# Looking up the first pair of embedding fields by one-hot matmuls in the opening of a DLRM tower

## The chip, the cores and the metric

One core of one Trainium2 chip runs the kernel in one launch. The metric is the device time of one execution in microseconds, median of three runs. A core has TensorE (PE; its weight loads are shown as PEld), VectorE (DVE), ScalarE (ACT), GpSimd (POOL) and SyncE (SP), and 16 DMA engines.

## The reference

A batch of 1024 rows has 32 categorical fields. Field f is looked up in its own table of 1,000 to 125,000 rows of 64 floats. All 496 pairs of fields meet in a bilinear form, and three dense layers follow; everything is float32:

```python
e = jnp.stack([tbl_0[ids[:, 0]], ..., tbl_31[ids[:, 31]]], axis=1)      # (1024, 32, 64)
rows, cols = np.triu_indices(32, k=1)
p, q = e[:, rows, :], e[:, cols, :]
pij = jnp.einsum('bpe,dpe,bpd->bp', p, kernel, q)                        # kernel (64, 496, 64)
z = pij @ W.T + b                                                        # 256 columns
h = jnp.concatenate([z, dense_ctx], axis=1)
h = jnp.maximum(h @ W_top1 + b_top1, 0.0)
h = jnp.maximum(h @ W_top2 + b_top2, 0.0)
y = h @ W_top3
```

Fields 30 and 31, the pair that the change is about, have tables of 1,000 rows each.

## The kernel before

The batch is worked on in four pieces of 256 rows (`PIECES`, `WIDTH`). Two neighbouring fields make a pair (16 of them, `FPAIRS`, numbered 0 to 15), two pairs make a quad. Pairs come in the order 15, 14, ..., 0 (`PAIR_ORDER`).

POOL gathers (`gathered`, L420 on): for each piece and pair four indirect DMAs, two fields times two tiles of 128 rows, with the rows' numbers from `ids_sb`. It goes through all 64 pairs in the order of `GATHERS`, in 16 cells, and waits only for a cell to come free. When its 256 gathers are done, it adds pairs of product buffers ("folds", L439) for the groups from number 98 on; DVE does some earlier folds (L527).

TensorE turns a gathered pair by transposes (`take`, L627) into a bank pair of PSUM: 128 rows (two fields of 64) by 256 columns. ACT copies it to `pairs_sb` (`copy_take`). In piece 0 each take has one pair, and the take of an even pair also makes the quad, by four more transposes of every other column, which ACT copies to `quads_sb`; in the other pieces SP moves quads by eight DMAs from `pairs_sb` (`move_quads`, L389).

A step (64 a piece) multiplies the embeddings of pairs by kernel blocks on TensorE (L760, 4 calls, each shown as two instructions), into one of three bank pairs; DVE multiplies the result by the second fields (L558 for quads, L564 to L570 for the inner steps) into `products`. Every two groups of two steps, TensorE sums the products with selector columns into `row_sums` (L663, L678; `reduce`); the sum of a folded group waits for its fold. Step 0 is pair 13 with the quad of pairs 14 and 15, step 1 pair 12 with it, steps 2 and 3 are inner steps of pairs 12 to 15, step 4 and 5 belong to pair 11, 6 and 7 to pair 10, 8 to 10 to pair 9, 11 to 13 to pair 8, 14 and 15 are inner steps. Takes of piece 0 stand before the step that needs them or one earlier: pair 12 before step 1, pair 11 before step 4, pair 10 before 5, pair 9 before 7, pair 8 before 10.

The bank pairs are handed round in the order written down in `FILLS`; the wait for one is that of the fill three before it. In the opening TensorE first makes the two halves of the head's weights (`w_rows` times `w_top1`, L623), takes pair 15, makes the head's bias (L614), and goes on with pair 14. ACT's queue has the copies in the same order. SP loads ids, `w_top1`, `w_rows`, biases, the identity, and then the kernel stream, 256 KB a load for two steps, in eight slots: loads 1 to 7 wait for pairs 15 to 9 of piece 0 to be gathered, later ones for their slot.

Of the kernel before, what the change touches and what calls it, by code (L numbers as in the profile page):

```python
# [4 lines left out]
EMB = 64  # L5
FIELDS = 32
BATCH = 1024
P = 128
# [22 lines left out]
TILES_A_PIECE = WIDTH // P  # L31

# [124 lines left out]
for _piece in range(PIECES):  # L157
    _count = 1 if _piece == 0 else BANK_COLS // WIDTH
    TAKES += [(_piece, sorted(PAIR_ORDER[at:at + _count])) for at in range(0, FPAIRS, _count)]
TAKE_OF_PAIR = {(piece, m): k for k, (piece, pairs) in enumerate(TAKES) for m in pairs}  # L160
# [5 lines left out]
for _k, (_piece, _pairs) in enumerate(TAKES):  # L166
    _first = min(first_step(_piece, m) for m in _pairs)
    if _piece == 0:
        if _k > 0:
            TAKES_BEFORE_STEP.setdefault(_first - (_k > 4), []).append(_k)  # L170
# [5 lines left out]
FILLS = [("weights", 0), ("weights", 1), ("take", 0)]  # L176
FILL_OF_STEP, FILL_OF_TAKE = [], {0: 2}
# [36 lines left out]
def completes_quad(pairs):  # L214

    return pairs[0] % 2 == 0 and pairs[0] > 0
# [7 lines left out]

def pair_index(i, j):
# [4 lines left out]
def dlrm_tower(nc, ids, tables, kernel_stream, w_rows, w_top1, b_rec, b_top1,  # L230
# [5 lines left out]
    with ExitStack() as ctx:  # L236
# [24 lines left out]
        identity_sb = sb("identity_sb", [P, P])  # L261
        pair_selector = sb("pair_selector", [P, 62])
# [12 lines left out]
        y_row = [layer[0:1, (H1_TILES + H2_TILES) * HALF:(H1_TILES + H2_TILES + 1) * HALF] for layer in layers]  # L275

# [18 lines left out]
        head_bias_ready = sem("head_bias_ready")  # L295
        quad_taken = sem("quad_taken")
        quads_moved = [sem(f"quads_moved{i}") for i in range(QUADS // QUADS_A_TAKE)]
# [52 lines left out]
        def _(sp):  # L350
# [31 lines left out]
            sp.dma_start(identity_sb[:, :], identity).then_inc(identity_loaded, 16)  # L382
            load_kernels(0)
            for load in range(1, KERNEL_SLOTS):

                sp.wait_ge(pair_gathered[load - 1], 16 * 2 * TILES_A_PIECE)
                load_kernels(load)
# [33 lines left out]
        def _(pool):  # L421
            pool.wait_ge(ids_loaded, 16)
            for n, (piece, m) in enumerate(GATHERS):
                cell = n % GATHER_CELLS
# [17 lines left out]
        def _(act):  # L442
# [25 lines left out]

            copy_weights(0, 0)
            copy_weights(1, 1)  # L470
            copy_take(0)
            for k in range(len(STEPS)):
# [43 lines left out]
        def _(dve):  # L516
# [11 lines left out]

            nc.vector.memset(pair_selector[:, :], 0.0)
# [12 lines left out]
            for k, (piece, g, i, units) in enumerate(STEPS):  # L542
# [9 lines left out]
                if kind == "quad":  # L552
                    if piece == 0:
                        dve.wait_ge(quad_taken, QUADS - n)
# [32 lines left out]
        def _(pe):  # L587
            matmul = nc.tensor.matmul

            def wait_bank_pair(k):  # L590
# [7 lines left out]
                elif kind == "take":  # L598
                    piece, pairs = TAKES[FILLS[before][1]]
                    pe.wait_ge(take_copied, fills_of_kind("take", before))  # L600
                    if piece == 0 and completes_quad(pairs):
                        pe.wait_ge(quad_taken, QUADS - pairs[0] // 2)
# [23 lines left out]

            def take(k):  # L627
# [228 lines left out]
```

## Time and profile before

| | us |
|---|---|
| median of 3 runs | 444.75 |
| lowest, highest | 444.70, 445.31 |
| the profiled execution | 444.44 |
| its span, first to last instruction | 442.6 |
| TensorE busy in it | 419.3 |
| DVE, POOL busy | 319.9, 311.4 |

Times in rows of the trace count from the start of the span. A row of the timeline has the start, the length from the first to the last of the merged instructions, the engine, the line of the kernel, the operation, the tensors, the count, and in brackets the idle time ahead of it and what ended that. A long row may hold several instructions with gaps between them.

### The profile page before, as it was taken

To read this page: it belongs to the slowest core of one execution; us is meant where nothing else is said; L and a number is where in the kernel's file an instruction comes from. 1 tells how busy PE (TensorE), PEld (TensorE's weight loads), DVE (VectorE), ACT (ScalarE), POOL (GpSimd) and SP (SyncE) were. 2 spreads that over 40 slices of the span, in tenths; PEclk is the share of its full clock that TensorE was granted. 3 is DMA by queue.
4 is the path that set the end of the run, shared out by engine and by line. 5 is a ranking of instruction groups with operands and counts; after the bars stand their busy time and mean duration, and the time that the engine had idled before them with its cause. 6 is when DMAs were issued, how large, how long until landed. Compare 5 with 4: busy or idle time off the path is not lost.

```text
span 442.6 us, 9401 instructions
## 1 busy us (share of the span) xinstructions
PE 419.3 (95%) x4012; PEld 281.7 (64%) x4012; DVE 319.9 (72%) x303; ACT 38.8 (9%) x68; POOL 311.4 (70%) x287
## 2 busy tenths in 40 slices
PE   3877899999999899999999999999999999999997
PEld 1555577676777676776766667676776777664442
DVE  1046577778789889898897989899899989970000
ACT  1311011010000000000100010101000000001213
POOL 5777777777777777777777777777789999940000
PEclk9969999999999999999999999999999999999999
DMA  5234454344456454644654555454563354000000
GB/s 164 85 74 147 122 147 133 97 122 122 102 159 173 126 147 124 166 123 131 161 166 106 161 130 165 120 166 122 146 176 106 104 136 125 25 1 1 0 1 0
DMA packets 36349, 50.74 MB, mean 115 GB/s; under 512 B 8370, under 2 KB 15282, under 8 KB 36308
## 3 DMA queue, kind: packets, MB, share of 16 engines
q1 hardware_dynamic: 28116, 41.74, 31.8%
q0 software_dynamic: 8192, 8.40, 9.7%
q8 instruction: 32, 0.52, 0.5%
q14 instruction: 9, 0.07, 0.1%
HBM read 43.82 MB, written 0.00 MB: 99 GB/s over the span
## 4 chain that ended last, share of the span: by engine, by line
PE 80%; POOL 9%; issue 4%; DVE 4%; DMA 1%; SPq 1%; ACT 0%; DVEq 0%; POOLq 0%; ACTq 0%
PE banks L760 46%; PE row_sums L663 18%; POOL gathered L432 7%; PE banks L710 6%; PE banks L637 3%; PE banks L721 3%; PE row_sums L678 2%; DVE products L558 2%; POOL products L439 1%; DMA gathered<-in_tbl,ids_sb 1%; DVE products L527 1%; DVE products L570 1%; DVE products L564 1%; SPq L400 1%; DMA ids_sb<-in_ids 0%
## 5 line engine op out<-in xcount | busy, mean ns | idle before, releaser
L432 POOL DMA_INDIRECT gathered<-in_tbl,ids_sb x256 | 248.3, 970 | 80.3 <-issue 73.1
L558 DVE TENSOR_TENSOR products<-banks,quads_sb 128x1024 f32<-128x1024 f32 x224 | 260.1, 1216 | 55.5 <-PE banks L760 42.3
L760 PE MATMUL banks<-pairs_sb,kernels 64*128 64x256 f32 x2048 | 248.4, 390 | 2.6 <-ACT pairs_sb L456 1.4
L760 PEld LDWEIGHTS banks<-pairs_sb,kernels 64*128 64x128 f32 x2048 | 192.1, 189 | 56.2 <-issue 27.3
L663 PE MATMUL row_sums<-products,quad_selector 128*32 128x256 f32 x1456 | 91.2, 383 | 0.9 <-POOL products L439 0.9
L439 POOL TENSOR_TENSOR products<-products 128x1024 f32<-128x1024 f32 x27 | 62.9, 2363 | 7.3 <-DVE products L558 7.2
L663 PEld LDWEIGHTS row_sums<-products,quad_selector 128*32 128x32 f32 x1456 | 41.1, 109 | 40.4 <-DVE products L558 10.3
L456 ACT ACTIVATE pairs_sb<-banks 128x256 f32<-128x256 f32 (+1 forms) x28 | 18.4, 658 | 187.3 <-PE banks L637 156.5
L637 PE MATMUL banks<-identity_sb,gathered 128*128 128x128 f32 x128 | 20.1, 286 | 9.5 <-DMA gathered<-in_tbl,ids_sb 7.5
L710 PE MATMUL banks<-sums,w_head 128*128 128x512 f32 x64 | 27.9, 594 | 0.0
L637 PEld LDWEIGHTS banks<-identity_sb,gathered 128*128 128x128 f32 x128 | 13.7, 142 | 19.8 <-issue 13.7
L583 DVE COPY quads_sb<-banks 1x128 f32<-1x128 f32 x2 | 0.6, 288 | 29.4 <-PE banks L733 29.4
L710 PEld LDWEIGHTS banks<-sums,w_head 128*128 128x128 f32 x64 | 12.1, 190 | 15.1 <-issue 15.1
L564 DVE TENSOR_TENSOR products<-banks,pairs_sb 128x1024 f32<-128x1024 f32 x16 | 19.4, 1213 | 1.5 <-PE banks L760 1.5
L466 ACT ACTIVATE sums<-row_sums 128x256 f32<-128x256 f32 x12 | 4.6, 383 | 157.1 <-PE row_sums L663 157.1
L527 DVE TENSOR_TENSOR products<-products 128x1024 f32<-128x1024 f32 x15 | 18.2, 1216 | 0.0
L623 PE MATMUL banks<-quads_sb 128*128 128x512 f32 x16 | 8.7, 708 | 7.2 <-DMA quads_sb<-in_w_rows 7.2
L678 PE MATMUL row_sums<-products,pair_selector 128*32 128x256 f32 x192 | 14.3, 381 | 0.0
L568 DVE TENSOR_TENSOR products<-banks,pairs_sb 64x512 f32<-64x512 f32 x16 | 11.1, 694 | 4.2 <-PE banks L760 3.8
L521 DVE TENSOR_TENSOR sums<-row_sums,sums 128x256 f32<-128x256 f32 x4 | 1.7, 419 | 13.8 <-PE row_sums L663 13.8
L540 DVE TENSOR_TENSOR b_head<-row_sums,b_top_sb 128x4 f32<-128x4 f32 x1 | 0.2, 161 | 15.3 <-PE row_sums L614 15.3
L570 DVE TENSOR_TENSOR products<-banks,pairs_sb 64x512 f32<-64x512 f32 x16 | 10.9, 682 | 0.2
(33 smaller groups left out, 63.8 us busy)
## 6 DMA issues: line engine op xcount, KB each, us to landing
kernels<-in_kernel_stream SPq DMA_DIRECT2D x128, 256.0 KB, 2.7
quads_sb<-pairs_sb SPq DMA_DIRECT2D x96, 64.0 KB
gathered<-in_tbl,ids_sb POOLq DMA_INDIRECT x256, 3.2
quads_sb<-in_w_top SPq DMA_DIRECT2D x1, 512.0 KB, 4.5
quads_sb<-in_w_rows SPq DMA_DIRECT2D x1, 512.0 KB, 5.5
w_top_sb<-in_w_top SPq DMA_DIRECT2D x1, 512.0 KB
ids_sb<-in_ids SPq DMA_DIRECT2D x1, 128.0 KB, 2.1
identity_sb<-in_identity SPq DMA_DIRECT2D x1, 64.0 KB, 4.5
```

Of the source, the lines that this page charges most:

```text
L432: nc.gpsimd.indirect_dma_start(gathered[:, cell // 2, t, cell % 2, EMB * odd:EMB * (odd + 1)], None, tables[field], bass.IndirectOffsetOnA ...
L439: nc.gpsimd.tensor_tensor(first, first, second, ALU.add).then_inc(group_folded["pool"], 1)
L456: nc.scalar.activation(pairs_sb[:, home, pairs[0]:pairs[-1] + 1, :], flat_bank_pair(FILL_OF_TAKE[k])[:, 0:count * WIDTH].rearrange("p (m w ...
L527: nc.vector.tensor_tensor(first, first, second, ALU.add).then_inc(group_folded["dve"], 1)
L558: nc.vector.tensor_tensor(quad_products(piece, g)[:, :, i, :, :], inner[:, :, :, :], second.to_broadcast([P, 2, 2, WIDTH]), ALU.mult).then ...
L564: nc.vector.tensor_tensor(made, inner[:, :, :, :], second.to_broadcast([P, 2, 2, WIDTH]), ALU.mult).then_inc(product_ready, 1)
L570: nc.vector.tensor_tensor(made[0:EMB], inner[0:EMB, :, 1, :], pairs_sb[0:EMB, home, n:last_n + 1:last_n - n, :], ALU.mult).then_inc(produc ...
L637: last = nc.tensor.transpose(flat_bank_pair(fill)[:, at:at + P], gathered[:, cell // 2, t, cell % 2, :], identity_sb[:, :])
L663: last = matmul(sums_bank(tile)[32 * s:32 * s + 32, :], columns, quad_tile(piece, g, part, s), start=tile < ROW_TILES - 1 and position == ...
L678: last = matmul(sums_bank(ROW_TILES - 1)[32 * s:32 * s + 32, :], pair_selector[:, 30 - row:62 - row], inner_products(piece, g, step - GROU ...
L710: last = matmul(bank_pair(fill)[:, i, :], w_head[:, tile, P * t:P * (t + 1)], sums[:, tile, half_columns(half)], start=tile == 0, stop=til ...
L760: last = matmul(bank_pair(FILL_OF_STEP[k])[:, chunk, WIDTH * i:WIDTH * (i + 1)], kernels[rows, load % KERNEL_SLOTS, at:at + P], pairs_sb[r ...
```

## The change

Pair 15 of piece 0 is no longer gathered. Its two fields' ids are broadcast over 125 partitions, and DVE compares them with row numbers, eight comparisons a field, which gives one-hot rows [125, 8, 256] for each field; the two tables lie in SBUF as [125, 8, 64]. TensorE multiplies them (`look_up`, 8 parts times 2 fields), field 30 into the upper 64 rows of the bank pair, field 31 into the lower ones. The ids, the row numbers, the identity and the tables are loaded by ACT's queue. The quad of pairs 14 and 15 in piece 0 is moved by eight DMAs of SP, in place of transposes and a copy. Pair 14 is taken first, then pair 15 looked up, then the second half of the head's weights is made. Loads 1 to 7 wait for pairs 14 to 8.

```diff
+LOOKED_UP = (0, PAIR_ORDER[0])
+ONE_HOT_ROWS = 1000
+ONE_HOT_PARTS = 8
+ONE_HOT_P = ONE_HOT_ROWS // ONE_HOT_PARTS
...
+TAKES[0:2] = [TAKES[1], TAKES[0]]
...
-        if _k > 0:
+        if _k > 1:
             TAKES_BEFORE_STEP.setdefault(_first - (_k > 4), []).append(_k)
...
-FILLS = [("weights", 0), ("weights", 1), ("take", 0)]
-FILL_OF_STEP, FILL_OF_TAKE = [], {0: 2}
+FILLS = [("weights", 0), ("take", 0), ("take", 1), ("weights", 1)]
+FILL_OF_STEP, FILL_OF_TAKE = [], {0: 1, 1: 2}
...
 def completes_quad(pairs):
-    return pairs[0] % 2 == 0 and pairs[0] > 0
+    return pairs[0] % 2 == 0 and 0 < pairs[0] < FPAIRS - 2
...
+        flat_products = products[0:ONE_HOT_P, :, :].rearrange("p b c -> p (b c)")
+        one_hot = flat_products[:, 0:2 * ONE_HOT_PARTS * WIDTH].rearrange("p (f k w) -> p f k w", f=2, w=WIDTH)
...
-            sp.dma_start(identity_sb[:, :], identity).then_inc(identity_loaded, 16)
             load_kernels(0)
+
+            for take in range(2):
+                m = TAKES[take][1][0]
+                sp.wait_ge(take_copied, take + 1)
+                for place, field in enumerate(QUAD_FIELDS):
+                    if field // 2 == m % 2:
+                        for part in range(2):
+                            first = EMB * (field % 2)
+                            sp.dma_start(quads_sb[SPLIT * place:SPLIT * (place + 1), 0, QUADS - 1, part, :],
+                                         pairs_sb[first + part:first + EMB:2, 0, m, :]).then_inc(first_quad_moved, 16)
             for load in range(1, KERNEL_SLOTS):
-                sp.wait_ge(pair_gathered[load - 1], 16 * 2 * TILES_A_PIECE)
+                sp.wait_ge(pair_gathered[load], 16 * 2 * TILES_A_PIECE)
                 load_kernels(load)
...
             for n, (piece, m) in enumerate(GATHERS):
+                if (piece, m) == LOOKED_UP:
+                    continue
...
+            for f in range(2):
+                field = 2 * LOOKED_UP[1] + f
+                nc.scalar.dma_start(lookup_ids[:, f, :],
+                                    ids_t[field:field + 1, 0:WIDTH].to_broadcast([ONE_HOT_P, WIDTH])
+                                    ).then_inc(lookup_rows_loaded, 16)
+            nc.scalar.dma_start(one_hot_row_sb[0:ONE_HOT_P, :], one_hot_row).then_inc(lookup_rows_loaded, 16)
+            nc.scalar.dma_start(identity_sb[:, :], identity).then_inc(identity_loaded, 16)
+            for f in range(2):
+                nc.scalar.dma_start(lookup_tables[:, f, :, :], tables[2 * LOOKED_UP[1] + f].rearrange(
+                    "(p k) e -> p k e", k=ONE_HOT_PARTS)).then_inc(lookup_tables_loaded, 16)
+
             copy_weights(0, 0)
-            copy_weights(1, 1)
             copy_take(0)
+            copy_take(1)
+            copy_weights(1, 3)
...
+            dve.wait_ge(lookup_rows_loaded, 16 * 3)
+            for part in range(ONE_HOT_PARTS):
+                for f in range(2):
+                    last = nc.vector.tensor_scalar(one_hot[:, f, part, :], lookup_ids[:, f, :],
+                                                   one_hot_row_sb[0:ONE_HOT_P, part:part + 1], None, ALU.is_equal)
+                last.then_inc(one_hot_made, 1)
             nc.vector.memset(pair_selector[:, :], 0.0)
...
-                    if piece == 0:
-                        dve.wait_ge(quad_taken, QUADS - n)
+                    if piece == 0 and n == QUADS - 1:
+                        dve.wait_ge(first_quad_moved, 16 * 8)
+                    elif piece == 0:
+                        dve.wait_ge(quad_taken, QUADS - 1 - n)
...
+            def look_up(k):
+                fill = FILL_OF_TAKE[k]
+                wait_bank_pair(fill)
+                pe.wait_ge(lookup_tables_loaded, 16 * 2)
+                for part in range(ONE_HOT_PARTS):
+                    pe.wait_ge(one_hot_made, part + 1)
+                    for f in range(2):
+                        last = matmul(bank_pair(fill)[EMB * f:EMB * (f + 1), 0, 0:WIDTH], lookup_tables[:, f, part, :],
+                                      one_hot[:, f, part, :], start=part == 0, stop=part == ONE_HOT_PARTS - 1,
+                                      tile_position=(0, EMB * f))
+                last.then_inc(filled, 1)
...
             make_head_weights(0, 0)
-            make_head_weights(1, 1)
             pe.wait_ge(identity_loaded, 16)
             take(0)
+            look_up(1)
+            make_head_weights(1, 3)
             make_head_bias()
```

The one-hot rows, the tables and the ids lie in the space of `products`, which DVE's first product overwrites later. On the host the ids are also given transposed (`ids_t`), and the row numbers as a small array.

## Rows read from the trace of the kernel before

**Rows 1.** The page: busy time of TensorE, and its busy tenths in 40 slices.

```profile
PE 419.3 (95%) x4012; PEld 281.7 (64%) x4012; DVE 319.9 (72%) x303; ACT 38.8 (9%) x68; POOL 311.4 (70%) x287
...
PE   3877899999999899999999999999999999999997
```

**Rows 2.** The chain that ended last, in order of time: start, length, what.

```profile
3.07 1.09 POOL gathered L432
...
41.92 4.07 DMA gathered<-in_tbl,ids_sb
...
48.08 1.86 PE row_sums L663 x32
49.94 3.65 PE banks L760 x32
...
324.37 0.94 POOL gathered L432
```

**Rows 3.** Who waited for whom: total, times, longest.

```profile
PE banks L637 <- DMA gathered<-in_tbl,ids_sb: 7.5, 5, 3.4
```

**Rows 4.** Timeline, around the first folds of POOL.

```profile
329.16 18.59 POOL L439 TENSOR_TENSOR products<-products 128x1024 f32<-128x1024 f32 x8
...
333.89 0.64 PE L663 MATMUL row_sums<-products,quad_selector 128*32 128x256 f32 x8 [0.87 <-POOL products L439]
```

**Rows 5.** The page's groups: POOL's gathers; busy, mean ns, idle before them.

```profile
L432 POOL DMA_INDIRECT gathered<-in_tbl,ids_sb x256 | 248.3, 970 | 80.3 <-issue 73.1
```

**Rows 6.** Timeline of the opening.

```profile
7.22 8.74 PE L623 MATMUL banks<-quads_sb 128*128 128x512 f32 x16 [7.22 <-DMA quads_sb<-in_w_rows]
...
12.56 1.02 ACT L445 ACTIVATE w_head<-banks 128x1024 f32<-128x1024 f32 x1 [10.55 <-PE banks L623]
...
16.95 0.94 POOL L432 DMA_INDIRECT gathered<-in_tbl,ids_sb  x1 [0.30 <-issue]
...
18.16 0.41 PE L637 MATMUL banks<-identity_sb,gathered 128*128 128x128 f32 x2 [0.30 <-issue]
...
19.54 0.41 PE L637 MATMUL banks<-identity_sb,gathered 128*128 128x128 f32 x2 [0.50 <-DMA gathered<-in_tbl,ids_sb]
...
20.42 1.81 PE L760 MATMUL banks<-pairs_sb,kernels 64*128 64x256 f32 x8 [0.47 <-ACT pairs_sb L456]
...
26.50 5.05 PE L760 MATMUL banks<-pairs_sb,kernels 64*128 64x256 f32 x24 [0.47 <-ACT pairs_sb L456]
...
32.39 1.14 PE L760 MATMUL banks<-pairs_sb,kernels 64*128 64x256 f32 x8 [0.47 <-ACT pairs_sb L456]
...
34.47 0.41 PE L637 MATMUL banks<-identity_sb,gathered 128*128 128x128 f32 x2 [0.94 <-DMA gathered<-in_tbl,ids_sb]
...
39.90 2.86 PE L760 MATMUL banks<-pairs_sb,kernels 64*128 64x256 f32 x24
...
46.12 0.41 PE L637 MATMUL banks<-identity_sb,gathered 128*128 128x128 f32 x2 [3.37 <-DMA gathered<-in_tbl,ids_sb]
```

**Rows 7.** Stretches: busy time by engine, granted clock of TensorE, DMA share, GB/s.

```profile
25.00:30.00 5.00, 4.53 (x21) 3.51 (x21) 1.23 (x1) 0.87 (x2) 3.78 (x5) 0.50 0.31 79
...
41.00:42.00 1.00, 1.00 (x14) 0.89 (x12) 0.92 (x1) 0.00 (x0) 0.69 (x2) 1.00 1.06 377
```

**Rows 8.** Groups by line and shape: two short instructions of DVE.

```profile
L521 DVE TENSOR_TENSOR sums<-row_sums,sums 128x256 f32<-128x256 f32 x4 | 1.7, 419 | 13.8 <-PE row_sums L663 13.8
...
L529 DVE MEMSET pair_selector<- 128x62 f32 x1 | 0.1, 110 | 0.8 <-PEq L847 0.8
```

**Rows 9.** The tile quads_sb: its DMAs from SP, min/median/max ns of issue.

```profile
L400 SPq DMA_DIRECT2D quads_sb<-pairs_sb x96: 600/601/1693, 123.0 to 360.4; - x96
```

**Rows 10.** The page's DMA issues: KB, us from issue to landing.

```profile
quads_sb<-in_w_rows SPq DMA_DIRECT2D x1, 512.0 KB, 5.5
```

**Rows 11.** Timeline around a fold of DVE.

```profile
175.73 1.22 DVE L527 TENSOR_TENSOR products<-products 128x1024 f32<-128x1024 f32 x1
176.12 1.64 POOL L432 DMA_INDIRECT gathered<-in_tbl,ids_sb  x1 [0.30 <-issue]
```

More of the change, by code:

```diff
@@ L222, in last_take_of, with rounds_gathered @@
     return TAKE_OF_PAIR[piece, m - m % 2 if with_quad else m]
+def rounds_gathered(n):
+    return n // GATHER_CELLS + (n % GATHER_CELLS > 0)
 def pair_index(i, j):
@@ L227, in pair_index, with dlrm_tower @@
     return i * FIELDS - i * (i + 1) // 2 + (j - i - 1)
-def dlrm_tower(nc, ids, tables, kernel_stream, w_rows, w_top1, b_rec, b_top1,
+def dlrm_tower(nc, ids, ids_t, one_hot_row, tables, kernel_stream, w_rows, w_top1, b_rec, b_top1,
                w_top2, b_top2, w_top3, dense_t, identity, out):
@@ L261, in dlrm_tower @@
         identity_sb = sb("identity_sb", [P, P])
+        one_hot_row_sb = sb("one_hot_row_sb", [P, ONE_HOT_PARTS])
         pair_selector = sb("pair_selector", [P, 62])
@@ L275, in dlrm_tower @@
         y_row = [layer[0:1, (H1_TILES + H2_TILES) * HALF:(H1_TILES + H2_TILES + 1) * HALF] for layer in layers]
+        flat_products = products[0:ONE_HOT_P, :, :].rearrange("p b c -> p (b c)")
+        one_hot = flat_products[:, 0:2 * ONE_HOT_PARTS * WIDTH].rearrange("p (f k w) -> p f k w", f=2, w=WIDTH)
+        _first = 2 * ONE_HOT_PARTS * WIDTH
+        lookup_tables = flat_products[:, _first:_first + 2 * ONE_HOT_PARTS * EMB].rearrange(
+            "p (f k e) -> p f k e", f=2, e=EMB)
+        _first += 2 * ONE_HOT_PARTS * EMB
+        lookup_ids = flat_products[:, _first:_first + 2 * WIDTH].bitcast(i32).rearrange("p (f w) -> p f w", f=2)
         banks = [pb(f"banks{i}", [P, 2, HALF]) for i in range(BANK_PAIRS)]
@@ L295, in dlrm_tower @@
         head_bias_ready = sem("head_bias_ready")
+        lookup_rows_loaded = sem("lookup_rows_loaded")
+        lookup_tables_loaded = sem("lookup_tables_loaded")
+        one_hot_made = sem("one_hot_made")
         quad_taken = sem("quad_taken")
+        first_quad_moved = sem("first_quad_moved")
         quads_moved = [sem(f"quads_moved{i}") for i in range(QUADS // QUADS_A_TAKE)]
@@ L601, in wait_bank_pair @@
                     if piece == 0 and completes_quad(pairs):
-                        pe.wait_ge(quad_taken, QUADS - pairs[0] // 2)
+                        pe.wait_ge(quad_taken, QUADS - 1 - pairs[0] // 2)
                 elif kind == "weights":
@@ L633, in take @@
                     cell = n % GATHER_CELLS
-                    pe.wait_ge(pair_gathered[cell], 16 * 2 * TILES_A_PIECE * (n // GATHER_CELLS + 1))
+                    pe.wait_ge(pair_gathered[cell], 16 * 2 * TILES_A_PIECE * rounds_gathered(n))
                     for t in range(TILES_A_PIECE):
@@ L789, in lay_out @@
         ids.reshape(B_TILES, P, FIELDS).transpose(1, 0, 2).reshape(P, B_TILES * FIELDS))
+    arrays["ids_t"] = np.ascontiguousarray(ids.T)
+    arrays["one_hot_row"] = np.arange(ONE_HOT_ROWS, dtype=np.float32).reshape(ONE_HOT_P, ONE_HOT_PARTS)
     for f in range(FIELDS):
```

## The prediction, made before the changed kernel ran

> **What bounds the kernel now.** I read the page first. TensorE is busy 95% of the span, DVE 72%, POOL 70%, and the only long lows of TensorE, ahead of its tail, lie in the first slices, 11 us each [rows 1]. So the kernel is TensorE-bound except in its opening. The chain that ended last, in order of time, says what holds the opening: gather after gather on POOL, from 3.07 to the one issued at 41.92, whose landing releases the take of pair 8; from there on the chain is TensorE's own [rows 2]. The waits of TensorE agree: 7.5 us on landing gathers, five times, the longest 3.4, all ahead of 47 us [rows 3]. The chain leaves TensorE only once more for long: at 324.37 it goes back to POOL [rows 2], through the last four gathers and two folds of POOL, to a sum of TensorE at 333.89 that had waited 0.87 us [rows 4]. POOL's own row is the cross-check: of its 80.3 us of idle time ahead of gathers 73.1 are issue, some 0.3 us each, hardly anything is a wait for a free cell [rows 5]. POOL is one unbroken queue from 3.07 to 347.75, and it touches TensorE's path twice, at 46 and at 333.
>
> **What is removed.** The four gathers of pair 15 in piece 0, the first four of POOL's queue. One costs 0.94 + 0.30 us; from 3.07 to 41.92 there are 31 of them, 1.253 us each [rows 2]. So each later gather starts 4 x 1.25 = 5.0 us earlier, the last pair of piece 3 as well as pair 8 of piece 0. Also gone are two transposes of pair 15 (0.4 us) and the four quad transposes of pair 14 (0.6 us) on TensorE, and the copy of that quad on ACT, which is idle there.
>
> **Is TensorE ready for gathers that land 5 us earlier?** I walk its new order, with durations from the timeline [rows 6]. Head weights 0 start when w_rows lands, 7.22, and end at about 12.4 (their copy on ACT starts at 12.56): half of the 16 instructions take 5.2 of the 8.74 us. Pair 14, now first on POOL, is issued by 7.9 and lands 2.6 us later, as pair 13 did (issued 16.95, taken 19.54): 10.5. Its take waits for nothing and ends at 12.8. The look-up is 16 calls, 32 instructions of 256 columns, on two column groups of 64. No row shows this shape. The sums run four column groups side by side, 16 calls in 1.86 us, 0.465 a round; the steps run two row groups side by side, 16 calls in 3.65 us, 0.456 a round [rows 2]. Side by side the look-up is 8 x 0.46 = 3.7 us, one after the other 16 x 0.46 = 7.4. I take 3.7, since both tiled rows overlap: 16.5. Head weights 1, 8.74 - 5.2 = 3.5 us: 20.0. Head bias with the wait for DVE's addition, 15.96 to 18.16: 2.2, so 22.2. Take of pair 13 and its copy, 19.54 to 20.42: 23.1. Step 0, 0.9: 24.0. Take of pair 12 with quad transposes and copy, some 1.4: 25.4. Steps 1 to 3, 2.8 at the full clock (24 instructions in 2.86 us at 39.90): 28.2. Take of pair 11 and copy, 0.9: 29.1. From step 4 at 32.39 to the end of step 9 at 42.76 before took 10.4, of which 0.94 was a wait on a gather at 34.47: 9.4, so 38.5. Pairs 13 to 9 land by 14.5, 19.5, 24.5, 29.5 and 34.5, each ahead of its take. Pair 8's last gather is issued at 36.9 and lands 2.6 us later, 39.5; before it needed 4.07, under a burst of kernel loads (377 GB/s from 41 to 42) [rows 2, 7]. That burst starts with load 7, which waited for pair 9 and now waits for pair 8 itself, so it can't collide with pair 8 again. Take 8 thus moves from 46.12 to about 39.6: the opening gives **6.5 us**.
>
> **The clock** was granted at 0.50 (1.2 GHz) from 25 to 30 [rows 7], behind waits for gathers; steps 1 to 3 took 5.05 us there [rows 6]. In the new order TensorE works nearly without a gap from 7.2 to 22. I count it at 2.4 GHz throughout; if it falls as before, steps 0 to 3 and two takes cost some 3.5 us more, the take stands at 42.0 and the opening gives 4.1.
>
> **What is added beside the path.** Six DMAs on ACT's queue, in an engine that has nothing to do till 12.56. They share the time in which w_rows lands; if that slips by 1 to 2 us, so does TensorE's walk, and 1.1 us of it is hidden under pair 8's landing. Sixteen comparisons on DVE, 125x256. Bounds: 0.11 us (a memset of 62 columns) and 0.42 (an addition of 256 columns from PSUM) [rows 8], 1.8 to 6.7 us in all; I take 0.35, 5.6. They start when ids and row have landed, at about 7, and end at 12.6, behind head weights 0; the memsets follow, and the sums want them much later. The quad goes by eight DMAs on SP, 0.6 us of issue each [rows 9], the last four after pair 15's copy at 17.0: issued by 19.4. Landing: 2.6 us (the gather above) to 5.5 (w_rows) [rows 10], so 22 to 25; DVE's first product wants it at 24.0. I count zero; at the upper end DVE starts 1 us late, which pair 8's landing hides. Queued behind these waits on SP are loads 1 to 3; they leave at 19.4 to 20.8 and are wanted from 26.3. Loads 4 to 7 are released by the pair after the one that released them before, at the old absolute times; load 7 leaves at 39.5, and step 14 wants it at about 46.
>
> **Where the gain stops.** After 47 us takes find their gathers landed. But at 333.89 TensorE waits for POOL's second fold [rows 4], and POOL has gained only its 5.0 us. TensorE arrives 6.5 us earlier, waits 0.87 + 1.5 us, and goes on 5.0 us earlier than before; POOL's first eight folds run without a gap to 347.75, so nothing is won back there. The saving is the smaller of POOL's 5.0 and the opening's gain plus 0.87. The opening may thus lose 2.4 us of its 6.5 before the end notices.
>
> **POOL against DVE.** A dozen gathers take 1.1 to 1.7 us; the mean of 970 ns, against 0.94 to 0.95 for most, makes some 6 us in all [rows 5]. The long ones start under a DVE fold (L527, two SBUF inputs): the one at 176.12 ends 0.81 us after the fold of 175.73 to 176.95 [rows 11]. After such a collision POOL's rhythm is tied to DVE's, so a shift of DVE against POOL turns into whole gathers, one more or less: the 5.0 may become 4 to 6. In the opening the comparisons may hold gathers up too: four start among them. If each waits for half a comparison, that is 4 x 0.17 = 0.7 us; if only instructions with two tensors in SBUF do it, nothing. I take 0.3.
> The Trainium skill ("SBUF — State Buffer", Who interferes with whom) says that a DVE instruction with two SBUF inputs contends with a GpSimd instruction that reads SBUF, with which the gather at 176.12 agrees (1.64 us), and that tensor_scalar can enter a two-port mode that blocks GpSimd for the whole instruction. By that rule the comparisons speak against the change; its price here is rival B's.
>
> **Sum.** 444.44 (the profiled execution; its span is 442.6) - 5.0 + 0.3 = 439.7. The median of the three runs is 0.3 above the profiled one, within their spread of 0.6; I say **439.8**.
>
> **Rivals.**
> A. The whole opening counts: POOL's rhythm falls well, by one gather and more, and 6.5 us stay: 437.9. For it: the collisions cost some 6 us. Against: POOL's queue is unbroken and only four gathers shorter.
> B. The comparisons shut POOL out as long as they run one behind the other, up to 5.6 us: POOL regains nothing, TensorE meets it at the old time, 444.4 to 445; with half of it, 442.2. For it: the gather held up at 176.12. Against: sixteen short instructions leave gaps.
> C. TensorE becomes the bound in the opening: the look-up runs one call after the other (+3.7) and the clock falls (+3.5): the take is at 45.7, and 0.4 + 0.87 = 1.3 us stay: 443.1. Either alone is absorbed.
> D. Slower: the tables come late. Rows and tables of 125 partitions, 0.78 MB, are carried by few of the 16 DMA engines. All together move 377 GB/s from 41 to 42 us, some 24 each [rows 7]. On one, 0.78 MB takes 33 us: landed at 36, TensorE's walk ends at 38.5 + (36 - 12.8) = 61.7, and the kernel takes 444.4 + 15.6 - 0.9 = 459.1. It decides from a landing at 21.3 on, some 18 us after the first issue, which is fewer than two engines; on five they land by 14. Against: 128-partition loads of 0.5 MB landed in 5.5 us [rows 10].
> The Trainium skill ("DMA: Bandwidth & Descriptors", Why a DMA increments its semaphore by 16 and not by 1) says that the largest number up to 16 that divides the slowest dimension of both sides is the number of engines, which would be 5 for 125 rows; no row here shows such a transfer.
>
> **Chances.** Forecast (4 to 5.6 saved) 0.58; A 0.12; B with half or all 0.12; C 0.11; D and other losses 0.07. The range takes in A and most of B and C: 437.8 to 442.8. Some 0.2% (0.9 us) is what a measurement of this kernel tells from no change. Faster 0.87: forecast, A, C and half of B; same 0.06, B in full; slower 0.07.
>
> **What would show it.** Right: POOL's first gather still at 3.1 and its last ending near 324.3; the take of pair 8 near 39.6, released by its gather; a look-up of 3.7 us; the clock at 1.0 between 20 and 31; TensorE's wait for L439 grown from 0.87 to some 2.4. Wrong: gathers longer than 0.95 before 15 us (B), a look-up that waits for tables (D), takes of pairs 12 to 8 that find their gathers long landed (C), or no wait for POOL's folds at all (A).

## The result: a gain half as large as forecast

The changed kernel takes 442.43 us (median of 6 runs, 441.6 to 443.86) against 445.01 (6 runs, 444.49 to 445.31): ratio 0.9943, 95% interval 0.9929 to 0.9956. It is faster by 2.6 us; the forecast was 439.8, a gain of 5.2 against this median. The median lies inside the stated range, but nearer to the numbers of two rivals (442.2 for half of B, 443.1 for C) than to the forecast's, so the time alone doesn't tell what happened. The profiled execution took 442.76, with a span of 440.7 against 442.6; it is the second slowest of the six, and the rows below explain its 1.9 us, not the whole 2.6.

The page of the changed kernel, as in [rows 1]: TensorE's busy time, its busy tenths and its granted clock in 40 slices of 11 us.

```profile
PE 422.5 (96%) x4038; PEld 282.5 (64%) x4038; DVE 324.8 (74%) x319; ACT 38.3 (9%) x67; POOL 308.3 (70%) x283
...
PE   0989999999999899999999999999999999999997
...
PEclk9979999999999999999999999999999999999999
```

The busy lows of the opening are nearly gone, yet the third slice has a granted clock of 0.7: TensorE is busy there and slow.

The timeline of its opening (start, duration, engine and line, operation, and in brackets the idle time before it with what ended it), which answers to [rows 6] and to the first rows of the chain in [rows 2].

```profile
5.35 1.09 POOL L472 DMA_INDIRECT gathered<-in_tbl,ids_sb  x1 [4.91 <-DMA ids_sb<-in_ids]
...
10.33 6.67 PE L683 MATMUL banks<-quads_sb 128*128 128x512 f32 x8 [10.33 <-DMA quads_sb<-in_w_rows]
10.51 5.07 DVE L584 TENSOR_SCALAR products<-products,one_hot_row_sb 125x256 f32<-125x256 int32 x16 [10.51 <-DMA one_hot_row_sb<-in_one_hot_row]
...
11.76 0.94 POOL L472 DMA_INDIRECT gathered<-in_tbl,ids_sb  x1 [0.30 <-issue]
...
13.01 0.95 POOL L472 DMA_INDIRECT gathered<-in_tbl,ids_sb  x1 [0.30 <-issue]
...
16.84 0.38 PE L709 MATMUL banks<-identity_sb,gathered 128*128 128x128 f32 x2
...
17.15 3.67 PE L694 MATMUL banks<-products 125*64 125x256 f32 x32
...
20.76 3.70 PE L683 MATMUL banks<-quads_sb 128*128 128x512 f32 x8
...
24.29 1.84 PE L674 MATMUL row_sums<-b_rec_sb,quads_sb 128*128 128x1 f32 x16
...
27.44 2.08 PE L833 MATMUL banks<-pairs_sb,kernels 64*128 64x256 f32 x8 [0.47 <-ACT pairs_sb L496]
...
29.57 1.22 DVE L618 TENSOR_TENSOR products<-banks,quads_sb 128x1024 f32<-128x1024 f32 x1 [3.23 <-PE banks L833]
...
31.46 3.80 PE L833 MATMUL banks<-pairs_sb,kernels 64*128 64x256 f32 x24 [0.47 <-ACT pairs_sb L496]
...
36.11 1.14 PE L833 MATMUL banks<-pairs_sb,kernels 64*128 64x256 f32 x8 [0.47 <-ACT pairs_sb L496]
...
45.20 0.44 PE L709 MATMUL banks<-identity_sb,gathered 128*128 128x128 f32 x2
```

Three things are to be seen. Both loads from which the opening starts land late: ids release POOL's first gather at 5.35 (3.07 before [rows 2]), w_rows release head weights 0 at 10.33 (7.22 [rows 6]). No take waits for a gather any more: the take of pair 8, at 45.20 (46.12), has no wait in brackets, so TensorE's own walk bounds the opening. And that walk runs slowly: the first eight instructions of head weights take 6.67 us where the next eight take 3.70, and step 0 takes 2.08 and steps 1 to 3 take 3.80 (1.13 and 2.86 in experiment 7 below, at the full clock).

Stretches of the opening: length, busy time by engine (with the number of instructions), granted clock, DMA share, GB/s.

```profile
3.00:4.00 1.00, 0.00 (x0) 0.00 (x0) 0.00 (x0) 0.32 (x1) 0.00 (x0) 1.00 0.91 87
26.00:27.00 1.00, 0.67 (x4) 0.25 (x3) 0.16 (x1) 0.00 (x0) 0.69 (x2) 0.79 0.98 326
27.00:28.00 1.00, 0.56 (x2) 0.50 (x4) 0.00 (x0) 0.38 (x1) 0.71 (x1) 0.50 0.70 240
31.00:32.00 1.00, 0.54 (x2) 0.50 (x4) 0.00 (x0) 0.87 (x2) 0.69 (x2) 0.50 0.08 21
34.00:35.00 1.00, 1.00 (x12) 0.76 (x8) 1.00 (x2) 0.00 (x0) 0.73 (x1) 1.00 0.16 33
```

The clock falls to 0.50 (1.2 GHz) after 26 and is back at 1.00 by 34. In the microsecond from 3 to 4 the DMA engines are 91% busy and move 87 GB/s. The same microsecond in the kernel before:

```profile
3.00:4.00 1.00, 0.00 (x0) 0.00 (x0) 0.00 (x0) 0.00 (x0) 0.93 (x1) 1.00 0.85 262
```

The timeline around the folds of POOL, as in [rows 4].

```profile
327.12 9.31 POOL L479 TENSOR_TENSOR products<-products 128x1024 f32<-128x1024 f32 x4
...
331.55 1.07 PE L735 MATMUL row_sums<-products,quad_selector 128*32 128x256 f32 x16
```

POOL's folds start 2.0 us earlier than before (329.16), not 5.0, and TensorE no longer waits for them. Comparing the start of every matmul with the kernels in the two traces gives the running balance: the changed kernel is 7.0 us late at step 0, 2.5 late at step 9, 0.85 ahead from the take of pair 8 on, with no change for 270 us, and 1.9 ahead after the folds. So 0.85 comes from the opening, and nearly all of the rest is the fold wait of 0.87 that is gone.

### The profile page after: what moved, and what is told of

It is laid out like the page before. It is cut to its first block, busy times and chain, and to the rows that moved or that the text cites. A ratio compares the mean times of both kernels' runs of the same rounds, so it can differ in the third digit from the quotient of the medians.

```text
span 440.7 us, 9477 instructions
## 1 busy us (share of the span) xinstructions
PE 422.5 (96%) x4038; PEld 282.5 (64%) x4038; DVE 324.8 (74%) x319; ACT 38.3 (9%) x67; POOL 308.3 (70%) x283
## 4 chain that ended last, share of the span: by engine, by line
PE 89%; DVE 5%; issue 2%; DMA 2%; SPq 1%; ACT 1%; DVEq 0%; ACTq 0%
PE banks L833 50%; PE row_sums L735 19%; PE banks L783 6%; PE banks L709 4%; PE banks L794 3%; PE row_sums L750 3%; PE banks L683 2%; DVE products L618 2%; DMA quads_sb<-in_w_rows 2%; PE banks L694 1%; DVE products L630 1%; PE banks L718 1%; DVE products L624 1%; DVE products L579 1%; SPq L438 1%
## 5 line engine op out<-in xcount | busy, mean ns | idle before, releaser
L472 POOL DMA_INDIRECT gathered<-in_tbl,ids_sb x252 | 245.1, 973 | 81.5 <-issue 72.3
L783 PEld LDWEIGHTS banks<-sums,w_head 128*128 128x128 f32 x64 | 12.1, 190 | 15.2 <-issue 15.2
L683 PE MATMUL banks<-quads_sb 128*128 128x512 f32 x16 | 10.4, 808 | 10.3 <-DMA quads_sb<-in_w_rows 10.3
L628 DVE TENSOR_TENSOR products<-banks,pairs_sb 64x512 f32<-64x512 f32 x16 | 11.1, 695 | 4.2 <-PE banks L833 3.8
L683 PEld LDWEIGHTS banks<-quads_sb 128*128 128x128 f32 x16 | 4.0, 260 | 15.2 <-DMA quads_sb<-in_w_rows 10.3
L584 DVE TENSOR_SCALAR products<-products,one_hot_row_sb 125x256 f32<-125x256 int32 x16 | 5.1, 391 | 10.5 <-DMA one_hot_row_sb<-in_one_hot_row 10.5
```

Of the source, the lines that this page charges most:

```text
L472: nc.gpsimd.indirect_dma_start(gathered[:, cell // 2, t, cell % 2, EMB * odd:EMB * (odd + 1)], None, tables[field], bass.IndirectOffsetOnA ...
L683: last = matmul(bank_pair(fill)[:, i, :], w_rows_sb[:, part, P * tile:P * (tile + 1)], w_top1_sb[:, part, :], start=part == 0, stop=part == 1)
L783: last = matmul(bank_pair(fill)[:, i, :], w_head[:, tile, P * t:P * (t + 1)], sums[:, tile, half_columns(half)], start=tile == 0, stop=til ...
```

## The experiments

Balance means the start of the nth kernel matmul against the kernel before, as above, in the profiled execution; negative is earlier. The kernel before ran at medians of 444.75 to 444.92 beside them.

**1. The six loads alone**, in the kernel before: nothing is looked up, they only land.

```diff
+            for f in range(2):
+                field = 2 * LOOKED_UP[1] + f
+                nc.scalar.dma_start(lookup_ids[:, f, :],
+                                    ids_t[field:field + 1, 0:WIDTH].to_broadcast([ONE_HOT_P, WIDTH])
...
-            sp.dma_start(identity_sb[:, :], identity).then_inc(identity_loaded, 16)
+            nc.scalar.dma_start(identity_sb[:, :], identity).then_inc(identity_loaded, 16)
+            for f in range(2):
+                nc.scalar.dma_start(lookup_tables[:, f, :, :], tables[2 * LOOKED_UP[1] + f].rearrange(
...
```

> The kernel before, with nothing but the six new loads on ACT's queue added (ids rows, row numbers, identity, two tables); pair 15 is still gathered and nothing is looked up. Theory 1, the loads hold up what the opening starts from: ids land 2.3 us later than before (5.1 in place of 2.8), w_rows some 3 us later (10.3 in place of 7.2), POOL's unbroken queue is late by 2.3 us as a whole, and the kernel takes 2 to 2.5 us more than before, about 447. Rival, the order of TensorE's work is what ate the saving and the loads are hidden: ids and w_rows land as before, and the time is that of before, 444.7 within 0.9.

Measured: 447.17 us (446.53 to 448.73), ratio 1.0053, 1.0033 to 1.0074. Its timeline:

```profile
4.81 1.09 POOL L447 DMA_INDIRECT gathered<-in_tbl,ids_sb  x1 [4.36 <-DMA ids_sb<-in_ids]
...
10.46 9.75 PE L651 MATMUL banks<-quads_sb 128*128 128x512 f32 x16 [10.46 <-DMA quads_sb<-in_w_rows]
...
47.87 0.66 PE L665 MATMUL banks<-identity_sb,gathered 128*128 128x128 f32 x2 [3.49 <-DMA gathered<-in_tbl,ids_sb]
```

The loads by themselves put ids 1.7 us and w_rows 3.2 us back, and POOL's whole queue with the ids: the take of pair 8 comes 1.75 us later. (The balance is +2.4 at the step behind it, +4.3 one step later, as the clock fell in the wait of 3.49, and +3.2 at the end.) So w_rows' slip is the loads' own, and most of the ids': 1.7 of the 2.3 us. It takes neither the comparisons nor the new order. What adds the rest in the changed kernel was not separated.

**2. The loads later**: identity first, the other five once w_top1 and w_rows have landed.

```diff
+            nc.scalar.dma_start(identity_sb[:, :], identity).then_inc(identity_loaded, 16)
+            act.wait_ge(head_inputs_loaded, 16 * 2)
             for f in range(2):
                 field = 2 * LOOKED_UP[1] + f
...
-            nc.scalar.dma_start(identity_sb[:, :], identity).then_inc(identity_loaded, 16)
```

> The changed kernel, but ACT issues the rows of ids, the row numbers and the tables only when w_top1 and w_rows have landed (the identity goes ahead of them). Theory 1: POOL starts at 3.1 again, w_rows lands by 7.5, the last gather ends near 324, TensorE's opening is some 2 to 3 us earlier than in the changed kernel even if the look-up waits for its tables till 16; the kernel takes 439.5 to 441. Rival, TensorE's own order and clock are the bound: the early landing is lost again on the way to the take of pair 8, which stays at 44 to 45, and the time stays at 442.4 within 0.9.

Measured: 444.66 (441.53 to 446.86), 0.9983, 0.9962 to 1.0004. It lies above the forecast of 439.5 to 441 and above its rival, 442.4 within 0.9.

```profile
3.47 1.09 POOL L472 DMA_INDIRECT gathered<-in_tbl,ids_sb  x1 [3.03 <-DMA ids_sb<-in_ids]
...
6.95 6.64 PE L684 MATMUL banks<-quads_sb 128*128 128x512 f32 x8 [6.95 <-DMA quads_sb<-in_w_rows]
...
13.09 4.88 DVE L585 TENSOR_SCALAR products<-products,one_hot_row_sb 125x256 f32<-125x256 int32 x16 [13.09 <-DMA one_hot_row_sb<-in_one_hot_row]
...
17.52 6.43 PE L695 MATMUL banks<-products 125*64 125x256 f32 x32 [3.71 <-DMA products<-in_tbl]
```

ids and w_rows are back at 3.47 and 6.95. But rows and tables, though they no longer meet w_rows, need 10 us, and the look-up waits 3.7 us for the tables, then takes 6.43 us, as the clock was granted at 0.50 there. Delay alone trades the loss for rival D's.

**3. Spread over more engines**: ids rows over 128 partitions, tables as 112 + 13 partitions, in the changed kernel.

```diff
-                                    ids_t[field:field + 1, 0:WIDTH].to_broadcast([ONE_HOT_P, WIDTH])
+                                    ids_t[field:field + 1, 0:WIDTH].to_broadcast([P, WIDTH])
...
+                table = tables[2 * LOOKED_UP[1] + f].rearrange("(p k) e -> p k e", k=ONE_HOT_PARTS)
+                for rows in (slice(0, 112), slice(112, ONE_HOT_P)):
+                    nc.scalar.dma_start(lookup_tables[rows, f, :, :], table[rows, :, :]
...
```

> The changed kernel, with the rows of ids broadcast over 128 partitions in place of 125, and each table loaded as 112 and 13 partitions, at the same place and time. Theory 1a, the 125-row transfers ride on five DMA engines and make a queue there that everything else must share: the rows are spread over 16, ids land at 3 to 4 in place of 5.1, w_rows at 8 to 9 in place of 10.3, the tables by 10 in place of 15.2; 440 to 441.5. Theory 1b, the 125 reads of one and the same row are slow whatever carries them: ids and w_rows land as late as in the changed kernel, 442.4 within 0.9.

Measured: 445.03 (442.43 to 446.67), 0.9998, 0.9978 to 1.0018, outside both forecasts. The packet records show what it did: a table packet found 9.6 in flight on average when it started, itself included (4.8 with 125 partitions), and the last was done at 11.3 instead of 15.2, rows at 7.32 instead of 10.51; but ids came later still, 6.15. The opening was 3.6 us ahead in the profiled execution, and the folds took 1.4 of it back. But that execution is the fastest of the twelve; what holds the others up, and so the median, no profile shows. Spreading hurries the loads at the cost of ids.

**4. The ids rows copied**: laid out 125 times in memory, so that the load reads as many bytes, but not one row over and over.

```diff
-                                    ids_t[field:field + 1, 0:WIDTH].to_broadcast([ONE_HOT_P, WIDTH])
+                                    ids_t[f, :, :]
```

> The changed kernel, with the two rows of ids laid out 125 times in memory, so that no row is read twice; same partitions, same bytes. Theory 1b (the repeated reads of one row are slow): ids land at 3 to 4, w_rows at 8 to 9; 440 to 441.5. Theory 1a (five engines): nothing moves, ids at 5.1, w_rows at 10.3, 442.4 within 0.9.

Measured: 442.04 (441.27 to 442.2), 0.993, 0.9916 to 0.9945. Its timeline, and the stretch from 3 to 4:

```profile
4.25 1.09 POOL L472 DMA_INDIRECT gathered<-in_tbl,ids_sb  x1 [3.81 <-DMA ids_sb<-in_ids]
...
9.33 5.40 PE L682 MATMUL banks<-quads_sb 128*128 128x512 f32 x8 [9.33 <-DMA quads_sb<-in_w_rows]
...
40.59 0.41 PE L708 MATMUL banks<-identity_sb,gathered 128*128 128x128 f32 x2 [0.22 <-DMA gathered<-in_tbl,ids_sb]
...
327.48 0.64 PE L734 MATMUL row_sums<-products,quad_selector 128*32 128x256 f32 x8 [0.46 <-POOL products L479]
...
329.69 0.64 PE L734 MATMUL row_sums<-products,quad_selector 128*32 128x256 f32 x8 [1.57 <-POOL products L479]
```

```profile
3.00:4.00 1.00, 0.00 (x0) 0.00 (x0) 0.00 (x0) 0.59 (x1) 0.00 (x0) 1.00 0.65 193
```

ids and w_rows come 1.1 and 1.0 us earlier than in the changed kernel: about as much as the theory of slow reads asked for, where that of five engines had none. The time itself is above the former's range, as the folds held it. The clock stayed at 1.0 in this opening, and the balance reached -5.5. Only 2.6 reached the end: TensorE waited 0.46 + 1.57 us for POOL's folds, and behind those waits the clock fell, as two stretches of the same trace show (32 instructions took 5.37 us there, 3.72 otherwise):

```profile
330.00:332.00 2.00, 2.00 (x16) 1.49 (x10) 0.00 (x0) 0.00 (x0) 2.00 (x2) 0.56 0.00 0
332.00:334.00 2.00, 2.00 (x14) 1.60 (x14) 1.27 (x2) 0.00 (x0) 2.00 (x1) 0.59 0.00 0
```

**5 and 6. POOL's folds one group later**, in experiment 4 and, as a control, in the kernel before.

```diff
-POOL_FOLDS_FROM = 98
+POOL_FOLDS_FROM = 99
```

> The kernel with the copied rows of ids, and POOL's folds begin one group later (group 98 is summed unfolded by TensorE). In the kernel with copied rows the take of pair 8 came 5.5 us early, and at POOL's first two folds TensorE gave back 2.9 us net (it waited 0.46 and 1.57 us and its clock fell for 3 us). Theory, the fold's wait caps the saving: without it some 3 us come back for 0.46 us of extra sums, 438.5 to 439.5. Rival, what is lost there is lost to DVE or PSUM and not to POOL: the time stays at 442 within 0.9.

> The kernel before, with POOL's folds from group 99 on and nothing else changed: a control for the one above. Theory: it spares the 0.87 us wait and pays 0.46 us of sums, 444.5 within 0.9. Rival, that folding one group less is itself a gain: 442 or less.

Measured: 439.79 (439.04 to 442.18), 0.9871, 0.985 to 0.9893; and in the kernel before 444.88 (443.3 to 445.9), 0.9995, 0.9979 to 1.0012. The knob alone is worth nothing; behind an earlier opening it is worth 2.2 us (the theory's range was missed by 0.3), and the profile has no wait of TensorE for the folds any more. That the end is a second gate shows here.

**7. Late, spread and copied**: 2, 3 and 4 together, with the rows copied 128 times.

```diff
+            nc.scalar.dma_start(identity_sb[:, :], identity).then_inc(identity_loaded, 16)
+            act.wait_ge(head_inputs_loaded, 16 * 2)
             for f in range(2):
...
-                                    ids_t[field:field + 1, 0:WIDTH].to_broadcast([ONE_HOT_P, WIDTH])
+                                    ids_t[f, :, :]
...
+                for rows in (slice(0, 112), slice(112, ONE_HOT_P)):
...
```

> The changed kernel, with the identity first on ACT's queue, the other loads only after w_rows has landed, the rows of ids copied 128 times in memory and the tables loaded as 112 and 13 partitions. Theory: POOL starts at 3.1 to 3.5, w_rows lands by 7.2, rows at 10 and tables at 11, the look-up starts by 13.5 and isn't held up, the take of pair 8 comes at 39.6 to 41 (it was 45.2), as the prediction had it; then the fold's wait caps it: 439.5 to 441. Rival, TensorE's order itself can't reach pair 8 before 43 whatever the loads do: 441.5 to 442.5.

Measured: 441.3 (439.89 to 443.54), 0.9924, 0.9902 to 0.9946; 0.3 us above the theory's range. The profiled execution is the fastest of the six, 439.89, with a mean granted clock of 1.0; four of the others had 0.992 to 0.995 and took 441.18 to 443.54. Its timeline:

```profile
3.52 1.09 POOL L472 DMA_INDIRECT gathered<-in_tbl,ids_sb  x1 [3.08 <-DMA ids_sb<-in_ids]
...
7.33 5.39 PE L685 MATMUL banks<-quads_sb 128*128 128x512 f32 x8 [7.33 <-DMA quads_sb<-in_w_rows]
...
12.88 3.67 PE L696 MATMUL banks<-products 125*64 125x256 f32 x32
...
23.05 1.13 PE L835 MATMUL banks<-pairs_sb,kernels 64*128 64x256 f32 x8 [0.47 <-ACT pairs_sb L496]
...
25.50 2.86 PE L835 MATMUL banks<-pairs_sb,kernels 64*128 64x256 f32 x24 [0.47 <-ACT pairs_sb L496]
...
39.95 0.41 PE L711 MATMUL banks<-identity_sb,gathered 128*128 128x128 f32 x2 [1.59 <-DMA gathered<-in_tbl,ids_sb]
...
326.90 0.64 PE L737 MATMUL row_sums<-products,quad_selector 128*32 128x256 f32 x8 [0.46 <-POOL products L479]
...
329.11 0.64 PE L737 MATMUL row_sums<-products,quad_selector 128*32 128x256 f32 x8 [1.57 <-POOL products L479]
```

This is the opening that the prediction described: the take of pair 8 at 39.95, released by its gather. The balance is -6.2 after it and -4.8 at the end; the folds keep most of the difference. That its time is the predicted one holds for this execution, not for the median, which is 1.5 us above the forecast.

**8. The same with the folds one group later.** The edit is that of experiment 5.

> The kernel above with POOL's folds from group 99 on. Theory: both caps gone, the opening's 5.5 to 6.5 us stay but for 0.46 us of sums and the 0.87 us that before lost anyway: 437.3 to 438.8. Rival, a next wait stands behind the fold's (kernel loads, quads moved, DVE): not below 439.5.

Measured: 438.91 (438.74 to 439.86), 0.9856, 0.9835 to 0.9877, the lowest median found and 0.1 above the theory's range. Its profiled execution is its slowest run, 439.86, with the clock at 0.50 from 24 to 30 (step 0 took 2.08 us); TensorE waits for no fold.

**9 to 12. Work for TensorE ahead of w_rows.** What makes the first eight instructions of head weights slow, and does the fall at 26 belong to it? Matmuls of zeros were put ahead of them, 14 in the changed kernel and 9 in experiment 8; as each call is two instructions, they ran past w_rows (to 15.2 and 11.6), so 8 and 4 were tried after that, the former with the folds of experiment 5 too. DVE writes the zeros first.

```diff
+            pe.wait_ge(zeros_ready, 1)
+            for _ in range(14):
+                matmul(row_sums[:, 0, :], zeros_sb[:, 0:P], zeros_sb[:, :], start=True, stop=True)
             pe.wait_ge(head_inputs_loaded, 16 * 2)
             make_head_weights(0, 0)
```

> The changed kernel with work that nobody uses on TensorE ahead of head weights 0: 14 matmuls of zeros, 128x512, from about 1.5 us on, in the bank that the head bias overwrites; all else is as in the changed kernel. In the changed kernel the first eight instructions of head weights take 6.67 us, the next eight 3.70, and the granted clock falls to 0.50 (1.2 GHz) from 27 to 33. Theory 1: the first eight are slow because TensorE comes from idleness, and with the filler ahead they take 3.7 to 4.5, so look-up and what follows come 2 to 3 us earlier; the fall at 27 follows the two short waits there (0.36 and 0.47 us beside half-busy microseconds) and stays: the take of pair 8 comes at 42.2 to 43.2 instead of 45.2, and the end is held by POOL's folds (they start 2.0 us earlier than in the kernel before), so the time is 442.2 to 442.6, as the changed kernel's. Theory 2: the fall goes with what TensorE did since its start, and goes too: the take at 39.8 to 41, the time still that of POOL's folds, 442.0 to 442.5, with a wait of over 1 us for them. Theory 3: the fall comes from the length of the work without a gap, and comes earlier with the filler: the take stays at 45 or later, the time 442.4 to 443.5.

> The best kernel so far (late, spread loads, POOL's folds from group 99 on), with 9 matmuls of zeros, 128x512, on TensorE ahead of head weights 0, from about 1.5 us on. Its runs lie at 438.7 to 439.9, and the profiled one, 439.9, had the clock at 0.50 from 24 to 30. Theory 1 (a slow start is idleness, the fall follows the short waits at 22 to 24): head weights 0 take 3.7 to 4.5 us instead of 6.58, the walk reaches pair 8 before its gather, the fall still comes in some runs but is hidden more under pair 8's gather (39.5 to 40.5): 438.2 to 439.2, with a smaller spread. Theory 2 (the fall goes with the slow start): no fall in the profile, 438.2 to 438.7. Theory 3 (a longer stretch of unbroken work brings the fall): 439 to 440.5, with the fall in most runs.

> The changed kernel with 8 matmuls of zeros (each is two instructions of 512 columns in the trace) instead of 14 ahead of head weights 0, and with POOL's folds from group 99 on, so that they can't hold the end. The filler of 14 ran from 1.45 to 15.3, past the landing of w_rows, and so put TensorE's walk 1.6 us later; this one should end at 10.0 to 10.6, where w_rows lands at about 10.3. Theory 1 (the late w_rows is one part of the loss, the slow start of TensorE another, and the fall of the clock a third that stays): head weights 0 take 3.6 us instead of 6.67 and end at 14.0, the walk is 3.0 us earlier, the clock still falls behind the short waits, the take of pair 8 comes at 42 to 42.5 instead of 45.2, and the time is 439.2 to 440.2. Rival: what TensorE does first doesn't matter, as something else (the pairs, the comparisons) is late next: the take stays at 44.5 or later, the time 441.8 to 442.6.

> The best kernel so far with 4 matmuls of zeros instead of 9 ahead of head weights 0: they end at 7.0 to 7.6, where w_rows lands at about 7.3. Theory 1: head weights 0 take 3.6 to 4.0 us instead of 5.4 to 6.6, the walk is 1.7 to 3 us earlier and reaches pair 8 ahead of its gather (landing 39.5 to 40) in executions without a fall of the clock, and at about it in those with one; the opening is then bound by POOL in both, and the runs lie close together at 438.2 to 438.9. Rival: the walk runs into the comparisons, whose rows land at 10.8: the look-up waits for them and gives back 1 us or more, and the time stays at 438.7 to 439.9.

Measured, with 14: 444.1 (443.7 to 445.69), 0.9987, 0.9975 to 0.9999. With 9: 441.09 (439.42 to 441.58), 0.9896, 0.9878 to 0.9914. With 8: 440.97 (440.15 to 442.03), 0.9906, 0.9889 to 0.9923. With 4: 439.03 (438.01 to 439.31), 0.986, 0.9841 to 0.9878. The first two lie outside all of their forecasts, as the filler ran too long. The timeline of the one with 8:

```profile
1.46 9.40 PE L768 MATMUL row_sums<-zeros_sb 128*128 128x512 f32 x16 [1.46 <-DVE zeros_sb L583]
...
10.69 3.60 PE L686 MATMUL banks<-quads_sb 128*128 128x512 f32 x8
...
15.79 3.67 PE L697 MATMUL banks<-products 125*64 125x256 f32 x32 [1.06 <-DMA products<-in_tbl]
...
25.96 1.56 PE L839 MATMUL banks<-pairs_sb,kernels 64*128 64x256 f32 x8 [0.47 <-ACT pairs_sb L498]
...
29.46 4.76 PE L839 MATMUL banks<-pairs_sb,kernels 64*128 64x256 f32 x24 [0.47 <-ACT pairs_sb L498]
...
43.91 0.44 PE L712 MATMUL banks<-identity_sb,gathered 128*128 128x128 f32 x2
```

Head weights 0 take 3.60 us in all four profiles: the slow first eight are TensorE's start out of idleness, and the filler carries that (with 4, its eight instructions took 6.11 us). The take of pair 8 moves to 43.91, not to 42 to 42.5, since the tables, on which the look-up waits 1.06 us, are late next; the time, 440.97, lies between the theory's and the rival's. Steps 1 to 3 take 3.98 to 5.23 us in all four profiles, where 2.86 is the full rate, so the fall does not come from the idle start. With 4 the time is that of experiment 8: the look-up waited 1.53 us and the runs did not draw together, as the rival had it, though it waited for the tables and not for the comparisons. The six runs with 9 show the price of the fall best, as they come in two sorts: 439.42 and 439.53 at a mean clock of 1.0, 441.06 to 441.58 at 0.992.

## Why the prediction missed by half

The start of each step in the opening, as predicted, in the changed kernel, and in experiment 7, where the loads no longer meet:

| step of TensorE's walk | predicted | changed kernel | experiment 7 |
|---|---|---|---|
| head weights 0 (w_rows landed) | 7.2 | 10.33 | 7.33 |
| look-up | 12.8 | 17.15 | 12.88 |
| head weights 1 | 16.5 | 20.76 | 16.48 |
| head bias | 20.0 | 24.29 | 20.02 |
| step 0 | 23.1 | 27.44 | 23.05 |
| steps 1 to 3 | 25.4 | 31.46 | 25.50 |
| step 4 | 29.1 | 36.11 | 29.20 |
| take of pair 8 | 39.6 | 45.20 | 39.95 |

**The step that failed** is "What is added beside the path", where six DMAs on ACT's queue were let share the time in which w_rows lands, at a slip of 1 to 2 us of which 1.1 would be hidden. The slip was 3.1 us. And the prediction did not let the ids slip at all, though they start POOL's whole queue: 2.3 us. Experiment 1 shows the loads alone doing all of the first and 1.7 us of the second. Two properties of the loads bear on it: reading one row 125 times (undone in 4, worth 1.1 us of ids and 1.0 of w_rows in the profiles; 5 has the same loads and 4.18 and 9.21) and going out at the same time as ids and w_rows (undone in 2). The prediction wrote the right alarm into its list of signs, "POOL's first gather still at 3.1", but had no term for it. This term alone was enough to miss: POOL's 5.0 less 2.3 is 2.7, and by the prediction's rule the end can't gain more, whatever the clock does. Without the two slips the walk would have ended at 42.1 with the sizes below, and by the same rule 4.9 would have stayed. That is an estimate, and a high one: experiment 7, which has neither slip, gained 3.6 by its median.

**The clock, counted at 2.4 GHz throughout**, was the second miss. It was granted at 0.50 from step 0 into steps 1 to 3, and the walk, 4.3 us late at step 0, was 7.0 late at step 4: 2.7 us, of the 3.5 that the prediction had priced for this case. The slow first eight of head weights, 6.5 us to the take where 5.2 were counted, add 1.3.

With these sizes the prediction's own sum comes out. Its walk ended at 38.5; 3.1 for w_rows, 1.3 for the slow start and 2.7 for the clock, less 0.4 that the steps between gave back, make 45.2. That leaves 46.12 - 45.20 = 0.9 of the opening; by its rule, the smaller of what POOL gains and the opening's gain plus 0.87, the end gets 1.8, and the spans differ by 1.9. This is rival C in its outcome, TensorE bound in the opening, and half in its reason: the clock fell, but the look-up was not serial. That C's take of 45.7 comes so near is chance, as late loads stand here where C had a serial look-up. The sign listed for A, no wait for POOL's folds at all, was there too, but not A's gain: TensorE came too late to wait. One smaller slip of the prediction's sum: with the 0.3 between median and profiled execution that it names, its 439.7 makes 440.0, not 439.8.

**What held.** POOL's gathers keep a rhythm of 1.25 us, so four fewer are worth 5.0; 2.3 went to the ids, and 0.7 more was gone by the folds, within the 4 to 6 that the prediction allowed for collisions. The look-up, of a shape that no row of before showed, took 3.67 us where 3.7 was taken: its two column groups run side by side. The comparisons took 5.07 us where 5.6 was taken. Rival B is refuted: the gathers at 11.76 and 13.01 took 0.94 and 0.95 us among the comparisons, so the 0.3 us put aside was nothing. The Trainium skill's rule on tensor_scalar and the shared port ("SBUF — State Buffer", Who interferes with whom) has no visible effect on these 16. The quad by DMA was hidden: DVE's first product, at 29.57, was released by TensorE.

**The second gate at the folds** was right, and experiments 4 and 7 show it closing: TensorE waits 0.46 + 1.57 us where it had waited 0.87 [rows 4]. In 7 the balance of -6.2 ends at -4.8, against "5.0 us earlier than before". What the prediction did not have is that the clock can fall behind these waits, as in 4.

**The few engines of rival D** were there, without deciding: tables of 125 partitions had 4.8 packets in flight, with 112 + 13 twice that. By the rule of the Trainium skill ("DMA: Bandwidth & Descriptors", Why a DMA increments its semaphore by 16 and not by 1) 125 rows go out on 5 engines, which the 4.8 agrees with. The tables landed at 15.2, ahead of the look-up at 17.15; where they came later (2) or the look-up sooner (the fillers with 8 and 4), it waited for them.

**What stays open** is what decides whether the clock falls in the opening: one kernel shows both, at about 2 us. In the changed kernel the fall lies among two short waits, 0.30 us ahead of the take at 26.44 and 0.47 for its copy, but experiment 7 has the same two and no fall in its profiled execution. In the profiles of the look-up without a filler the fall goes with the slow start: where the first eight of head weights took 6.58 to 6.67 us (the changed kernel, 2, 5, 8), step 0 took 2.08; where they took 5.38 to 5.40 (3, 4, 7), it took 1.13, with a later fall in the opening of 3 only. Kernels 4 and 5 have the same opening and lie on either side, so this is a matter of the execution. But the fillers, with 3.60, fell too, so the start can't be the cause by itself. Which of the ids' other neighbours costs the rest of their delay (4.25 in experiment 4, 3.07 before) was not separated. Nor is it known why the repeated row is slow: on 128 partitions (3) the comparisons were released 3.2 us sooner and 195 GB/s moved from 3 to 4, and yet the ids were later.

## What to carry to other kernels

Do not count a new load in the first microseconds as beside the path: list every load already in flight there, and price a slip for each that starts a queue, not only for the one that the walk waits for. Issue a load just ahead of its use, from distinct rows, on a partition count that many engines can share. Late or spread alone only moved the loss (444.66, 445.03); distinct rows alone gave an earlier opening, and with the folds shifted 439.79, against 438.91 with all three. When an opening gets faster, look for the next place where the same queue meets the path (here POOL's folds, 280 us later) and retune it together with the change: one group later cost nothing and kept what the folds would have taken.

## What the runs showed of the hardware

- Loading one 1 KB row over and over onto 125 partitions slows what goes out beside it: from 3 to 4 us the DMA engines moved 69 to 91 GB/s in the four profiles with that load (experiment 1, the changed kernel, the fillers of 14 and 8), 193 and 244 with the same bytes from distinct rows (4, 5), 262 without the loads; POOL's first gather started at 4.81 to 5.35, 4.25 and 4.18, and 3.07. The lengths of the rows' packets do not carry it: 54 ns on average with the filler of 8, where the first gather was as late (5.24), against 86 in the changed kernel and 55 with distinct rows.
- Out of idleness TensorE's first eight 512-column instructions took 5.4 to 6.7 us, with matmuls of zeros ahead of them 3.60; the granted clock reads 1.0 in both cases, so this loss is not to be seen in that column.
- A wait of 1.57 us at the folds, in a TensorE that is busy otherwise, was followed by a stretch granted 0.56 to 0.59 in experiment 4 and by none in experiments 3 and 7.
